# The last two tiles' results summed by token on TensorE in place of a scatter and a reload

**Trace summary.** One profiled execution on the slowest core, in us unless ns is written; L12 is line 12 of the kernel. 1 busy time (PEld: TensorE's weight loads), 2 busy tenths in 40 slices (PEclk: granted clock), 3 DMA queues, 4 the chain that ended last, 5 costly groups with the idle time before them and its releaser, 6 DMA issues.

```text
span 129.4 us, 2940 instructions
## 1 busy us (share of the span) xinstructions
PE 111.7 (86%) x854; PEld 101.8 (79%) x855; DVE 59.5 (46%) x219; ACT 65.8 (51%) x139; POOL 56.0 (43%) x72
## 2 busy tenths in 40 slices
PE   6998999999999899868999999999999999980000
PEld 6898999999999799745888888979988899970000
DVE  0500377525755635649954444444554444620063
ACT  3675588967845840149644465546544655520000
POOL 6230730489179758913773334333333344335000
PEclk9999999999999999999999999999999999999655
DMA  2999999999932001230102321111111000011373
GB/s 73 362 306 316 294 361 366 389 317 316 299 73 68 0 21 42 69 65 0 61 26 65 104 62 44 28 48 23 42 57 41 8 20 25 20 44 44 116 257 122
DMA packets 18450, 16.16 MB, mean 125 GB/s; under 512 B 2153, under 2 KB 14572, under 8 KB 18434
## 3 DMA queue, kind: packets, MB, share of 16 engines
q1 hardware_dynamic: 17280, 13.77, 35.4%
q0 software_dynamic: 1152, 2.18, 5.0%
q10 hardware_dynamic: 2, 0.00, 0.0%
HBM read 12.57 MB, written 3.59 MB: 125 GB/s over the span
## 4 chain that ended last, share of the span: by engine, by line
PE 71%; DMA 9%; DVE 7%; issue 5%; POOL 3%; ACT 2%; SPq 0%; POOLq 0%; DVEq 0%
PE cond_out L950 12%; PE cond_out L892 7%; PE cond_out L894 7%; PE cond_out L893 7%; PE bank L1071 6%; PE small L1080 6%; PE bank L1080 6%; PE bank L892 4%; DMA wi_raw<-pair_out 3%; PE bank L893 3%; PE bank L894 3%; DMA wi_raw<-slot_rows 2%; POOL slot_rows L397 2%; DMA slot_rows<-rows,slot_u 2%; DMA pair_out<-y_sb,pair_no 2%
## 5 line engine op out<-in xcount | busy, mean ns | idle before, releaser
L432 POOL DMA_INDIRECT pair_out<-y_sb,pair_no x20 | 19.7, 983 | 32.7 <-DVE y_sb L824 29.6
L397 POOL DMA_INDIRECT slot_rows<-rows,slot_u x16 | 16.2, 1011 | 20.2 <-DVE slot_u L688 16.5
L950 PE MATMUL cond_out<-h_sb,wo_sb 128*128 128x128 f32 x192 | 24.6, 279 | 0.3 <-ACT h_sb L472 0.3
L950 PEld LDWEIGHTS cond_out<-h_sb,wo_sb 128*128 128x128 f32 x192 | 22.7, 192 | 0.7 <-issue 0.5
L540 ACT ACTIVATE h_sb<-cond_out,wi_raw 128x512 f32<-128x512 f32 x20 | 13.7, 687 | 17.3 <-PE cond_out L894 17.0
L892 PE MATMUL cond_out<-w_hi,slot_xlo 128*128 x40 | 17.5, 438 | 0.2 <-DVE slot_xlo L810 0.2
L472 ACT ACTIVATE h_sb<-bank 128x512 f32<-128x512 f32 x22 | 13.0, 598 | 5.9 <-PE bank L894 5.2
L894 PE MATMUL cond_out<-w_hi,slot_xhi 128*128 x40 | 15.8, 396 | 0.0
L893 PE MATMUL cond_out<-w_lo,slot_xhi 128*128 x40 | 15.8, 395 | 0.0
L810 DVE TENSOR_TENSOR slot_xlo<-tokens_ps,slot_xhi 128x128 fp32r<-128x128 f32 x18 | 5.2, 288 | 22.6 <-ACT slot_xhi L536 22.6
L816 DVE SCALAR_TENSOR_TENSOR h_sb<-cond_out,wi_raw,h_sb 128x512 f32<-128x512 f32 x20 | 14.8, 740 | 0.0
(11 more groups left out here) (128 smaller groups left out, 179.1 us busy)
## 6 DMA issues: line engine op xcount, KB each, us to landing
w_raw<-in_L_ffn_W SPq DMA_DIRECT2D x16, 256.0 KB, 5.4
w_sb<-in_L_ffn_W SPq DMA_DIRECT2D x8, 256.0 KB, 6.0
wi_raw<-slot_rows SPq DMA_DIRECT2D x20, 66.0 KB, 1.9
wi_raw<-in_L_cond_wi SPq DMA_DIRECT2D x4, 256.0 KB, 4.2
wo_sb<-in_L_cond_wo SPq DMA_DIRECT2D x4, 256.0 KB, 5.3
wi_raw<-pair_out SPq DMA_DIRECT2D x4, 256.0 KB, 4.0
slot_rows<-pad SPq DMA_DIRECT2D x1, 528.0 KB, 5.8
wi_raw<-in_L_cond_swi SPq DMA_DIRECT2D x2, 256.0 KB, 3.1
```

Of the source, the lines that this page charges most:

```text
L397: pool.indirect_dma_start(slot_rows[:, :], bass.IndirectOffsetOnAxis(slot_u[:, r:r + 1], 0), rows[:, r, :], None).then_inc(s_rows_out[u == ...
L432: pool.indirect_dma_start(pair_out[:, :], bass.IndirectOffsetOnAxis(pair_no[:, j % STEPS:j % STEPS + 1], 0), y_sb[:, j % OUTS, :], None, b ...
L950: ins = mm(o, wo_sb[:, wi_of(u, q), k, :], h_sb[:, q, k * S + h * P:k * S + (h + 1) * P], start=(k == 0), stop=(k == KC - 1))
```

**Old kernel.**

| what | value |
|---|---|
| time, median of 3 runs | 131.27 us (130.89 to 131.66) |
| profiled execution, own time | 131.15 us |
| its span | 129.4 us |
| granted TensorE clock, mean | 0.966 |
| TensorE matmul busy | 111.7 us (86%) |
| VectorE busy | 59.5 us (46%) |
| ScalarE busy | 65.8 us (51%) |
| GpSimd busy | 56.0 us (43%) |
| scatter of tile results (L432) | 20 instructions, mean 983 ns |
| TensorE's granted clock, last four fortieths of the span | 9, 6, 5, 5 tenths |

**Reference program.**

```python
def _L0_ffn_ref(X, Wg, bg, W1, W2, W3):
    logits = X @ Wg + bg
    topv, topi = jax.lax.top_k(logits, 2)
    w = softmax(topv)
    xs = X[:, :, None, :] * w[..., None]
    out = X
    for e in range(8):
        h = silu(xs @ W1[e]) * (xs @ W3[e])
        y = h @ W2[e]
        out = out + where(topi == e, y, 0.0).sum(axis=2)
    return out
...
x = x + _L0_ffn_ref(_L0_cond_ref(x, ...), ...)
```

**Change tried.** The two last tiles' results are kept in SBUF and no longer scattered. For each of them a one-hot matrix (row of the tile by token) is made by comparing the token number that each row carries with an iota; TensorE multiplies it by the tile's result, and VectorE adds the sums to the base. `pair_out` is cleared beforehand, since not all of its rows are written now, and the closing part (the reload, the additions, the stores) stands in each branch. The rows of the five early tiles are overwritten with padding once they are loaded, so that a late tile doesn't hold them again.

```diff
@@ -173,6 +173,11 @@
         y_sb = sb("y_sb", [P, OUTS, D])
         pair_no = sb("pair_no", [P, STEPS], U32)
 
+        last_y = wo_sb.rearrange("p s k d -> p (s k d)")[:, 2 * T:2 * T + 2 * D].rearrange("p (i d) -> p i d", d=D)
+        last_ps = [cond_out[:, i // 2, (i % 2) * BANK:(i % 2) * BANK + TPB * D].rearrange("p (t d) -> p t d", d=D)
+                   for i in range(B)]
+        token_no = w13_raw[:, 0, :]
+        one_hot = wo_sb.rearrange("p s k d -> p (s k d)")[:, 0:2 * T].rearrange("p (i t) -> p i t", t=T)
         pairs_sb = wi_raw[:, 0:2 * TOPK, :].rearrange("p r (c d) -> p (r c) d", d=D)
         pair_of = pairs_sb.rearrange("p (t k) d -> p t k d", k=TOPK)
         slot_x = wi_raw[:, 2 * TOPK:, :].rearrange("p t f -> p (t f)")[:, 0:STEPS * ROW].rearrange("p (t c) -> p t c", c=ROW)
@@ -196,6 +201,7 @@
         PARTS = [(TPB * b, TPB * (b + 1)) for b in range(B)]
         s_back = [sem(f"pairs_loaded{i}") for i in range(len(PARTS))]
         s_out = sem("out_stored")
+        s_zero, s_tno, s_hot, s_keep, s_acc = sem("pairs_cleared"), sem("token_numbers_ready"), sem("one_hot_ready"), sem("last_y_kept"), sem("last_tiles_summed")
 
         s_pool, s_const, s_pad = sem("pool_step"), sem("constants_ready"), sem("pad_ready")
         s_w13l, s_base = sem("w13_lo_ready_gpsimd"), sem("base_ready")
@@ -285,12 +291,15 @@
             for e in range(E):
                 sp.dma_start(w2_sb[:, e, :].rearrange("p (k d) -> p k d", d=D),
                              W2[e].rearrange("(k p) d -> p k d", p=P)).then_inc(s_w2, 16)
-            sp.wait_ge(s_pad, 2)
+            sp.wait_ge(s_pad, 3)
             in_front = slot_rows[0:E * REGION, :].rearrange("(e r) c -> r e c", e=E)[0:P, :, :]
             at_end = slot_rows[E * REGION:, :].rearrange("(k r) c -> r k c", r=P)
             sp.dma_start(in_front, pad[:, :].unsqueeze(1).to_broadcast([P, E, ROW])).then_inc(s_fill, 16)
             sp.dma_start(at_end, pad[:, :].unsqueeze(1).to_broadcast([P, 2, ROW])).then_inc(s_fill, 16)
 
+            sp.dma_start(pair_out.rearrange("(p r) d -> p r d", r=PAIRS),
+                         pad[:, 0:D].unsqueeze(1).to_broadcast([P, PAIRS, D])).then_inc(s_zero, 16)
+
             def row_of(j):
                 return sp.value_load(tile_row[0:1, bass.ds(j, 1)], min_val=0, max_val=SLOT_ROWS - P)
 
@@ -305,8 +314,13 @@
             first_rows = [row_of(j) for j in range(EARLY - 1)]
             sp.wait_ge(s_rows_out[0], 16 * TOPK * TPB * (NU - 1))
             for j in range(EARLY):
-                load_tile(0, j, first_rows[j] if j < len(first_rows) else None)
-            sp.wait_ge(s_fill, 32)
+                if j == len(first_rows):
+                    first_rows.append(row_of(j))
+                load_tile(0, j, first_rows[j])
+            for j in range(EARLY):
+                sp.wait_ge(s_tile[j], 16)
+                sp.dma_start(slot_rows[bass.ds(first_rows[j], P), :], pad[:, :]).then_inc(s_fill, 16)
+            sp.wait_ge(s_fill, 16 * (EARLY + 2))
             sp.wait_ge(s_tab, 3)
             late_row = row_of(EARLY)
             sp.wait_ge(s_rows_out[1], 16 * TOPK * TPB)
@@ -324,24 +338,31 @@
             def wait_stored(j):
                 sp.wait_ge(s_pair[j % OUTS], 16 * (j // OUTS + 1))
 
+            back = pair_out.rearrange("(p r) d -> p r d", r=PAIRS)
+            o = out.rearrange("b (p t) d -> p b (t d)", t=TPB)
+
+            def closing():
+                for i, (a, b) in enumerate(PARTS):
+                    sp.dma_start(pairs_sb[:, TOPK * a:TOPK * b, :], back[:, TOPK * a:TOPK * b, :]).then_inc(s_back[i], 16)
+                for i in range(B):
+                    sp.wait_ge(s_res, i + 1)
+                    sp.dma_start(o[:, i, :], x_of_batch[:, i, :]).then_inc(s_out, 16)
+
             def wait_others(j):
-                with sp.If(used > j):
+
+                if j + 2 == TILES:
+                    closing()
+                    return
+                with sp.If(used < j + 3):
+                    closing()
+                with sp.Else():
                     wait_stored(j)
-                    if j + 1 < TILES:
-                        wait_others(j + 1)
+                    wait_others(j + 1)
                 sp.end_ifs()
 
-
-            for j in range(ALWAYS - OUTS, ALWAYS):
+            for j in range(ALWAYS - 2 - OUTS, ALWAYS - 2):
                 wait_stored(j)
-            wait_others(ALWAYS)
-            back = pair_out.rearrange("(p r) d -> p r d", r=PAIRS)
-            for i, (a, b) in enumerate(PARTS):
-                sp.dma_start(pairs_sb[:, TOPK * a:TOPK * b, :], back[:, TOPK * a:TOPK * b, :]).then_inc(s_back[i], 16)
-            o = out.rearrange("b (p t) d -> p b (t d)", t=TPB)
-            for i in range(B):
-                sp.wait_ge(s_res, i + 1)
-                sp.dma_start(o[:, i, :], x_of_batch[:, i, :]).then_inc(s_out, 16)
+            wait_others(ALWAYS - 2)
             sp.wait_ge(s_out, 16 * len(PARTS))
 
         @block.gpsimd
@@ -365,6 +386,7 @@
             pool.memset(pad[:, :], 0.0).then_inc(s_pad, 1)
             pool.wait_ge(s_pad, 1)
             pool.memset(pad[:, D:D + 1].bitcast(I32), NOWHERE).then_inc(s_pad, 1)
+            pool.memset(pad[:, D + 2:D + 3], float(NOWHERE)).then_inc(s_pad, 1)
 
             link(pool.memset(earlier[:, :], 1.0))
             pool.affine_select(out=earlier[:, :], in_=earlier[:, :], compare_op=ALU.is_gt, fill=0.0, base=0,
@@ -386,6 +408,8 @@
             for u in range(NU):
                 r = rows[:, TOPK * TPB * u:TOPK * TPB * (u + 1), D].bitcast(I32)
                 count(r.rearrange("p (t k) -> p t k", k=TOPK), [[TOPK, TPB], [1, TOPK]], start=TOPK * TPB * u, mult=PAIRS)
+                r = rows[:, TOPK * TPB * u:TOPK * TPB * (u + 1), D + 2]
+                count(r.rearrange("p (t k) -> p t k", k=TOPK), [[1, TPB], [0, TOPK]], start=TPB * u, mult=NT)
 
             assert (B, E) == (4, 8)
 
@@ -433,11 +457,16 @@
                                         y_sb[:, j % OUTS, :], None, bounds_check=TOPK * T - 1,
                                         oob_is_err=False).then_inc(s_pair[j % OUTS], 16)
 
-            for j in range(TILES):
-                if j < ALWAYS:
+            pool.wait_ge(s_w13h, 2 * E)
+            pool.wait_ge(s_w13ld, 4)
+            pool.iota(token_no.rearrange("p (t q) -> p t q", q=P), pattern=[[1, NT], [NT, P]], base=0, channel_multiplier=0,
+                      allow_small_or_imprecise_dtypes=True).then_inc(s_tno, 1)
+            pool.wait_ge(s_zero, 16)
+            for j in range(TILES - 2):
+                if j < ALWAYS - 2:
                     store_pairs(j)
                 else:
-                    with pool.If(used > j):
+                    with pool.If(used > j + 2):
                         store_pairs(j)
                     pool.end_ifs()
                 if j == HEAD:
@@ -735,7 +764,7 @@
             wi_lo_of(1)
             x_lo(1)
             x_lo(2)
-            dve.wait_ge(s_const, 12 + NU)
+            dve.wait_ge(s_const, 12 + 2 * NU)
 
             def gate(u):
                 gate_input(u)
@@ -853,10 +882,42 @@
             for j in range(3, HEAD):
                 step(0, j)
 
+            def add_last(i):
+                a, b = PARTS[i]
+                dve.wait_ge(s_acc, i + 1)
+                link(V.tensor_tensor(base[:, a:b, :], base[:, a:b, :], last_ps[i], ALU.add))
+
+            def closing():
+
+                done = steps[0]
+                dve.wait_ge(s_base, 2)
+                for i in range(B - 1):
+                    add_last(i)
+                for i, (a, b) in enumerate(PARTS):
+                    if i == 1:
+                        add_last(B - 1)
+                    dve.wait_ge(s_back[i], 16)
+                    part = slice(a, b)
+                    link(V.tensor_tensor(res[:, part, :], base[:, part, :], pair_of[:, part, 0, :], ALU.add))
+                    V.tensor_tensor(res[:, part, :], res[:, part, :], pair_of[:, part, 1, :], ALU.add).then_inc(s_res, 1)
+                steps[0] = done
+
+            def mark_tokens(j, i):
+                V.tensor_scalar(one_hot[:, i, :], token_no, slot_x[:, j % STEPS, D + 2:D + 3], None, ALU.is_equal).then_inc(s_hot, 1)
+
+            def keep_y(j, i):
+                dve.wait_ge(s_td, j + 1)
+                V.tensor_copy(last_y[:, i, :], y_ps[j % 2][:, 0:D]).then_inc(s_keep, 1)
+
             def finish(j):
+                dve.wait_ge(s_tno, 1)
+                mark_tokens(j - 1, 0)
                 gated_hidden(j, j % 2, j % STEPS)
-                for k in range(j - 2, j + 1):
-                    copy_y(0, k)
+                copy_y(0, j - 2)
+                mark_tokens(j, 1)
+                keep_y(j - 1, 0)
+                keep_y(j, 1)
+                closing()
 
             def others(j):
 
@@ -875,13 +936,6 @@
                     step(n, HEAD + i)
             used = count_used(dve)
             others(ALWAYS - 1)
-
-            dve.wait_ge(s_base, 2)
```

(17 more changed lines are left out.)

**After the run.** Faster: a run takes 1.2% less time than it did.

The changed kernel took 130.26 us (median of 20 runs, 128.56 to 133.42), the kernel before 131.31 us beside it (20 runs, 130.29 to 133.62). Some executions of either kernel are disturbed and run slower; without them the ratio is 0.9882 (95% interval 0.9851 to 0.9912): 1.2% faster, some 1.55 us of 131.3, where 2.5 were forecast. By this ratio the 131.27 us of before become 129.7, inside the forecast range of 128.0 to 130.0. The profiled execution took 130.5 us with a span of 128.7, longer than the ratio gives, so its parts are read here, and not its sum.

The account below looks back on a forecast made before the run. Bound at the end by a chain no engine fills: last scatter, reload of pairs, additions, stores. -2.69 + 0.2 = -2.5 us, plus perhaps 0.1 for a comparison, gave 128.8 us, range 128.0 to 130.0.

Parts of the forecast that it names:

- The cause of the gain: Closing chain: the last two scatters leave it, so the reload can start 2.69 us sooner.
- The side costs: Work added by the change: hidden behind transfers or in idle time, except about 0.2 us and perhaps 0.1 us.
- The 16 products: TensorE after the last tile: about 4.3 us, from 116.1 to 120.5, hidden before the reload's second part lands (about 122.1).
- the forecast's rival: TensorE at half clock in the 16 products: they end near 124.8, time about 131.9 us; chance of slower 0.06.
- VectorE's two comparisons over 1024 columns: VectorE near the end: about 1.1 us each, in idle time; perhaps 0.1 us for the one ahead of the gating product.
- Its fourth addition of sums: VectorE between the reload's first and second parts: costs about 0.2 us, given 0.26 us of idle time there.
- The clearing of the pairs and the overwrites of the early tiles: Run while SyncE has nothing to do, as it waits 7.5 us for the late tile table anyway.
- the reload's landing: Closing chain: reload moved 2.69 us earlier, its 4.07 us to the second landing kept; second part lands about 122.1.
- The start of the reload itself: SyncE waits only for the scatter of 114.76, so the reload starts 2.69 us sooner; first part there at 120.96.

**Why the prediction was right in direction and too large.**

**The cause of the gain was right.** The kernel ends with a chain of transfers, and the change takes two serial scatters off it. The reload waits for a scatter that in the kernel before was issued 2.69 us ahead of the last one, and from the issue of that scatter to the end of the last addition pass 10.43 us instead of 12.50. With the two scatters simply left out and nothing in their place the kernel ran at 0.9876 of the time before (0.9826 to 0.9927), the changed kernel at 0.9882 (0.9851 to 0.9912): the shorter chain is the gain, and what replaces the scatters costs nothing that the times of whole runs resolve. The forecast was a gain of 2.5 us, to 128.8 us; by the ratio it was 1.55 us, to 129.7.

**The side costs were rightly held to be hidden.** The 16 products that sum the last two tiles on TensorE were put at 4.3 us and took 4.2, at a mean granted clock of 1.00, the level of 2.4 GHz; the forecast's rival, by which TensorE falls to half its clock there and the kernel ends slower, did not come about. VectorE's two comparisons over 1024 columns, which make the one-hot matrices, were put at 1.1 us each and took 0.74; VectorE still had 0.47 us of idle time before the last gating product. Its fourth addition of sums, put at 0.2 us on the chain, cost nothing, since VectorE was idle 0.99 us behind it. The clearing of the pairs and the overwrites of the early tiles, added alone to the kernel before, gave 0.9971 of its time (0.9940 to 1.0002).

**The step that failed is the reload's landing, which was carried over unchanged.** The forecast moved the whole reload of the pairs 2.69 us ahead and left its second part, of four, the 4.07 us from issue to landing that it had before. In the changed kernel it took 4.92 us, because its issue lasted 1.55 us instead of 0.76, and VectorE waited for it. In a second execution the issue lasted 1.57 us, and VectorE waited for the fourth part too, whose issue took 1.10 us instead of 0.43. From the scatter's issue to the last addition's end the forecast implied 12.50 - 2.5 = 10.0 us; the two executions of the changed kernel had 10.43 and 10.59. The start of the reload itself was a little better than forecast, 2.47 us after the scatter's issue instead of 5.55 - 2.69 = 2.86, as only 0.11 us lay between the landing and SyncE's first issue, instead of 0.50.

**A second cost was not in the sum at all.** The forecast took everything ahead of the scatter that the reload now waits for as it was. But the last stretch of three tiles ahead of it, from one tile's product with W2 to that of the third tile after it, took 8.39 us in all three traces without the sums and 8.58 to 8.85 us in all five with them. TensorE begins a transposition late there, beside a 16 KB load of instructions that the other three lack; the cause was not tested and stays open. With 0.43 and 0.59 us in the closing part and 0.31 and 0.26 us here, the two executions leave an estimated 1.65 to 1.76 us of the 2.5, near the 1.55 of the comparison.

**Why the issue is long.** An issue of the reload takes 0.33 to 0.43 us undisturbed. In the eight traces of the two kernels and their variants every longer one (0.76 to 1.84 us) ends 0.36 to 0.38 us after the end of a 16 KB load of instructions, as if its own work began only then. Before the change such a load begins during the wait for the last scatter, and only its last 0.39 us meet the second issue (120.70 to 121.46, load to 121.09); with the clearing and the overwrites alone added it is over before, and that issue takes 0.43 us. The earlier reload meets a load nearly whole: 1.55 and 1.57 us in the two executions of the changed kernel. Taking the reload out of SyncE's branches left the issue at 1.70 us, branching before the wait left it at 1.39, and with ScalarE issuing the reload it was 1.84. So neither the branch nor the issuing engine makes the difference; it goes with the load. That the load is the cause is argued from these ends, and from one trace in which the load that falls among the first tile loads elsewhere came 3 to 4 us later and the long issue moved with it; no run took the load away. A load beside it is not enough, either: before the change the reload's first issue lay wholly within one and took 0.33 us. Which issues are held, and whose code is loaded, stays open.

The Trainium skill, in "Runtime: NRT & Kernel Launch", section "Instruction fetch mechanics", says that each engine's instruction memory is refilled by DMA in blocks of 16 KiB, and that a taken branch out of the loaded pages waits for such a fetch. The traces agree on the block for queue 8 (11 transfers in the changed kernel, 0.18 MB). That the wait seen here is the one at a branch is not shown: no branch stands between the reload's first issue, of 0.34 us, and its second, of 1.55. The Trainium skill's "DMA: Bandwidth & Descriptors", section "Issuing engines are not separate DMA queues", says that DMAs end on the same 16 engines whoever issues them, and that issuing on several engines saves only the sequencer's time; the run in which ScalarE issued the reload fits this (0.9882 of the time before, no gain over SyncE).

**What stays open is part of the size.** The same kernel gave 0.9882 in the first comparison and 0.9807 (0.9757 to 0.9857) in a second one, so the forecast of 2.5 us is not excluded by the second. The part ahead of the last tile varies by more than the effect that was missed: TensorE's last product group began at 116.31 us in one execution of the changed kernel and at 115.31 in another, and at 114.88 before. At the first tile's product with W2 the first of these executions was already 1.11 us later than the kernel before (65.43 against 64.32), the second 0.17 us (64.49); in the first, a tile load whose issue took 1.56 us beside a load of instructions stands in the chain of waits.

**What to carry to other kernels.**

Taking serial transfers off the closing chain is worth most of their length on that chain, if the work that replaces them fits under the transfer that remains: here an earlier start by 2.69 us shortened the closing part by 2.07 us and the kernel by some 1.55, and 16 products of 4.2 us fitted under a reload. When a part of the chain is moved earlier, ask what it now coincides with, and do not carry its old duration over; look at each DMA issue's own duration, and at what the queues of the kind "instruction" do at the time. One trace is not enough to charge a delay of a microsecond ahead of the change to the change: here the front was 1.4 us later in one execution, 0.4 in the next, and the writes suspected of it, added alone, gave 0.9971 of the time. What recurs in every trace with the change, such as the 0.2 to 0.5 us in its last tiles, is to be charged to it.

**What was not expected of the hardware.**

A DMA issue of the reload on SyncE or ScalarE that takes 0.33 to 0.43 us can take 1.0 to 1.8 us beside a 16 KB load of instructions, and then ends 0.36 to 0.38 us after the load (second issue: 1.55, 1.57, 1.70, 1.39 and, from ScalarE, 1.84 us). The transfer lands later by about as much: 4.92 us after its issue began instead of 4.07, but 3.37 and 3.31 us after the issue ended. VectorE's comparison of 128x1024 f32 against one column took 0.74 us, less than two of its 128x256 additions (0.42 us each).
